# Post-norm attention and mixture-of-experts layer: gate logits with the gate weights held fixed in TensorE, transposed back inside the first layer

**Trace summary.** The page is one execution under the profiler, slowest core; times in us unless marked ns, Lnnn a source line. Parts: engine busy times, 40 slices in busy tenths (PEclk is TensorE's granted clock), DMA queues, the critical chain, the costliest instruction groups (busy, mean ns, idle before and its releaser), DMA issues.

```text
span 363.9 us, 7666 instructions
## 1 busy us (share of the span) xinstructions
PE 314.6 (86%) x2175; PEld 281.3 (77%) x2175; DVE 257.8 (71%) x1033; ACT 191.6 (53%) x423; POOL 196.7 (54%) x223
## 2 busy tenths in 40 slices
PE   3788798989999999999949999999999899999400
PEld 1354687779788798888949999999998899899300
DVE  2884779676777786755746767766666688887585
ACT  1043775853647365461314565565655456677753
POOL 4059648697564564655530444444467657585600
PEclk9988999999999999999978999999999999999755
DMA  7957426312211125222332344444369997887974
GB/s 238 369 191 257 118 59 167 96 39 88 77 68 69 62 75 168 76 91 75 126 130 66 115 136 139 128 142 126 118 154 223 263 233 186 202 213 197 303 259 161
DMA packets 31528, 54.63 MB, mean 150 GB/s; under 512 B 4897, under 2 KB 22817, under 8 KB 31489
## 3 DMA queue, kind: packets, MB, share of 16 engines
q1 hardware_dynamic: 23280, 29.82, 27.4%
q0 software_dynamic: 8208, 24.32, 23.0%
HBM read 29.73 MB, written 24.40 MB: 149 GB/s over the span
## 4 chain that ended last, share of the span: by engine, by line
PE 47%; ACT 12%; issue 12%; POOL 10%; DVE 10%; DMA 7%; SPq 2%; ACTq 0%; DVEq 0%
PE bank L1029 19%; PE bank L1051 10%; POOL rows_in L550 7%; PE bank L998 4%; PE bank L1038 4%; PE bank L913 3%; DMA rows_in<-x,slot 3%; PE bank L793 3%; ACT squares L635 3%; DMA stage<-rows_in 2%; ACT x L661 2%; POOL w2rlo L504 2%; POOL rough L523 2%; ACT hthi L677 2%; PE bank L935 2%
## 5 line engine op out<-in xcount | busy, mean ns | idle before, releaser
L586 POOL DMA_INDIRECT rows_out<-stage,place x71 | 69.0, 971 | 75.4 <-ACT stage L749 62.9
L550 POOL DMA_INDIRECT rows_in<-x,slot x64 | 64.7, 1010 | 39.5 <-DVE slot L1249 22.9
L749 ACT ACTIVATE stage<-bank,weight 128x256 f32<-128x256 f32 x71 | 29.8, 470 | 35.2 <-PE bank L1051 30.3
L1029 PE MATMUL bank<-w1hi,xthi 128*128 x142 | 39.9, 363 | 5.4 <-issue 5.2
L1342 DVE TENSOR_TENSOR xtlo<-bank,xthi 128x512 fp32r<-128x512 f32 (+1 forms) x36 | 24.3, 678 | 22.7 <-ACT xthi L681 21.7
L1029 PE MATMUL bank<-w1lo,xthi 128*128 x142 | 36.9, 341 | 0.0
L1029 PE MATMUL bank<-w1hi,xtlo 128*128 x142 | 36.9, 341 | 0.0
L734 ACT ACTIVATE stage<-bank 128x384 f32<-128x384 f32 (+1 forms) x36 | 17.5, 486 | 35.0 <-PE bank L1029 18.3
L673 ACT ACTIVATE mix<-bank 128x512 f32<-128x512 f32 x24 | 14.1, 589 | 36.3 <-PE bank L913 26.2
L913 PE MATMUL bank<-xthi,ws1hi 128*128 128x512 f32 x96 | 31.3, 407 | 0.3 <-DVE xs L1336 0.3
L935 PE MATMUL bank<-ws2hi,hthi 128*128 128x256 f32 x96 | 28.3, 295 | 2.6 <-issue 1.9
(11 more groups left out here) (236 smaller groups left out, 879.8 us busy)
## 6 DMA issues: line engine op xcount, KB each, us to landing
stage<-rows_in SPq DMA_DIRECT2D x71, 133.0 KB
xs<-rows_out POOLq DMA_DIRECT2D x12, 512.0 KB
xs<-x SPq DMA_DIRECT2D x8, 512.0 KB, 8.8
out<-xs SPq DMA_DIRECT2D x7, 512.0 KB
stage<-w_t SPq DMA_DIRECT2D x8, 384.0 KB, 4.0
rows_in<-clear SPq DMA_DIRECT2D x16, 133.0 KB
rows_out<-stage,place POOLq DMA_INDIRECT x71
stage<-w_t SPq DMA_DIRECT2D x2, 512.0 KB, 3.9
```

Of the source, the lines that this page charges most:

```text
L550: pool.indirect_dma_start(rows_in[0:E * CAP, :], bass.IndirectOffsetOnAxis(slot[:, q * G + t, k:k + 1], 0), x2[q % 2][:, t, :], None).then ...
L586: pool.indirect_dma_start(rows_out[:, :], bass.IndirectOffsetOnAxis(place[:, 2 * j + b:2 * j + b + 1], 0), by[j % 4][:, b * C:(b + 1) * C] ...
L749: ins = act.activation(by[j % 4][:, b * C:(b + 1) * C], bank_y[:, b * C:(b + 1) * C], ACT.Copy, scale=weight[:, j // 2 % 2, at_w:at_w + 1])
L1029: mm = pe.matmul(bank_h[j % 2][:, b, 0:F], bx[j % 2][:, (2 * b + k) * P:(2 * b + k + 1) * P], w[:, bass.ds(e, 1), k, :], start=(a == 0), s ...
```

**Timings so far.**

- median of three runs: 366.26 us
- the profiled execution: 365.68 us, span 363.9 us
- mean granted clock of TensorE: 0.949 of full speed
- PE busy: 314.6 us, 86%
- DVE busy: 257.8 us, 71%
- POOL busy: 196.7 us, 54%
- ACT busy: 191.6 us, 53%
- 46.2 to 64.0 us (first group): PE 16.57 of 17.80, DVE 15.90, ACT 12.23, clock 1.00
- 64.0 to 85.0 us (second group): PE 19.61 of 21.00, DVE 15.40, ACT 14.86, POOL 16.74
- 101.0 to 181.0 us (last five groups): PE 78.74 of 80.00
- ACT evicting 128x512 (L673), x24: mean 589 ns

**Reference program.**

```python
x = layernorm(x + attn(x, w_qkv, w_conv1))            # x: 2 x 2048 x 256
xf = x.reshape(-1, 256)                               # 4096 tokens
scores = softmax(xf @ gate_w.T, axis=-1)              # 8 experts
top_vals, top_idx = top_k(scores, 2)
w_dense = zeros((T, 8)).at[arange(T)[:, None], top_idx].set(top_vals)
h = einsum('td,ehd->teh', xf, W1)                     # H = 192
y, g = split(h, 2, axis=-1)
eo = einsum('teh,edh->ted', y * silu(g), W2)
z = einsum('te,ted->td', w_dense, eo) + gated_mlp(xf, Ws1, Ws2)   # shared expert, width 384
out = layernorm(x + z)
```

**Change tried.** The 16 columns of the gate (8 experts, high and low part) become the weights that PE holds, and the 512 tokens of a group stream past them: 4 matmuls of 512 columns in place of 16 of 16 columns. The result, 16 x 512, lies transposed in bank 0. ACT copies it to the tile `gated`, and PE transposes it back into bank 2 in four steps, which it does between the two halves of the first layer's step m = 0. PE's wait for `s_slot` moves to these transposes. ACT's copy stands in its queue ahead of everything else of the group. The tile for it is laid over small tiles that are used later only.

```diff
@@ -141,21 +141,22 @@
         spare = sb("spare", [P, NBK])
         place = sb("place", [P, NBK], I32)
         logits = sb("logits", [P, G, E])
+        gates = sb("gates", [P, GT])
+        gated = gates[0:2 * E]
+        ln2t = gates[:, 0:5 * NT].rearrange("p (n t) -> p n t", n=5)
         i8 = sb("i8", [P, G, 8], mybir.dt.uint32)
         sel = sb("sel", [P, K, G, E])
         chosen = sb("chosen", [P, (G + 1) * E], BF16)
         slotf = sb("slotf", [P, G, E])
         begin = sb("begin", [P, E])
         squares = sb("squares", [P, 2, C], BF16)
-        below = sb("below", [P, 4, E])
-        tanh = sb("tanh", [P, 4, E])
-        exps = sb("exps", [P, 2, 4, E])
+        below, tanh = (gates[:, n:n + 4 * E].rearrange("p (t e) -> p t e", t=4) for n in (5 * NT, 5 * NT + 4 * E))
+        exps = gates[:, 5 * NT + 8 * E:5 * NT + 16 * E].rearrange("p (n t e) -> p n t e", n=2, t=4)
         share = sb("share", [P, 2, 4])
         second = sb("second", [P, 2, 4])
         weight = sb("weight", [P, 2, 4])
         onesb = sb("onesb", [P, P], BF16)
         trib = sb("trib", [P, P], BF16)
-        ln2t = sb("ln2t", [P, 5, NT])
         ebase = sb("ebase", [P, E])
         above = sb("above", [P, E])
         under = sb("under", [P, E])
@@ -245,6 +246,7 @@
         s_x2, s_xtp, s_xhi, s_xt = sem("x2"), sem("x2t_psum"), sem("x2t_hi"), sem("x2t")
         s_rs, s_vareps = sem("ln1_rstd"), sem("ln1_var_eps")
         s_lg, s_m = sem("logits"), sem("chosen")
+        s_gt, s_gted = sem("logits_t"), sem("logits_t_copied")
         s_pos, s_slot, s_sc = sem("positions"), sem("slots"), pair("scattered")
         s_lsum, s_top8, s_idx, s_sel, s_place, s_tmp = (
             sem(f"route_{n}") for n in ("logits", "top8", "index", "masks", "places", "terms"))
@@ -690,6 +692,8 @@
             high(7)
             act.preload_act_table(ACT.Silu)
             for g in range(NG):
+                act.wait_ge(s_gt, g + 1)
+                act.activation(gated[:], banks[0][0:2 * E, :], ACT.Copy).then_inc(s_gted, 1)
                 if g == 1:
                     high(8)
                     high(9)
@@ -889,15 +893,20 @@
                     mm.then_inc(s_xtp, 1)
 
             def logits_of(g):
+                pe.wait_ge(s_xt, g + 1)
+                steps = [(xt, k) for xt in (xthi, xtlo) for k in range(KC)]
+                for a, (xt, k) in enumerate(steps):
+                    mm = pe.matmul(banks[0][0:2 * E, :], gate[:, k].rearrange("p h e -> p (h e)"), xt[:, k, :],
+                                   start=(a == 0), stop=(a == len(steps) - 1))
+                mm.then_inc(s_gt, 1)
+
+            def logits_rows(g):
                 if g:
                     pe.wait_ge(s_slot, g)
-                pe.wait_ge(s_xt, g + 1)
+                pe.wait_ge(s_gted, g + 1)
                 for t in range(G):
-                    steps = [(xt, k) for xt in (xthi, xtlo) for k in range(KC)]
-                    for a, (xt, k) in enumerate(steps):
-                        mm = pe.matmul(banks[2][:, t * 2 * E:(t + 1) * 2 * E], xt[:, k, t * P:(t + 1) * P],
-                                       gate[:, k].rearrange("p h e -> p (h e)"),
-                                       start=(a == 0), stop=(a == len(steps) - 1))
+                    mm = pe.transpose(banks[2][:, t * 2 * E:(t + 1) * 2 * E], gated[:, t * P:(t + 1) * P],
+                                      ident[0:2 * E, 0:2 * E])
                 mm.then_inc(s_lg, 1)
 
             def first_layer(g, m):
@@ -912,6 +921,8 @@
                     for a, (w, xt, k) in enumerate(steps):
                         mm = pe.matmul(bank[:], w[:, k, o:o + P], xt[:, k, :],
                                        start=(a == 0), stop=(a == len(steps) - 1))
+                    if m == 0 and h == 0:
+                        logits_rows(g)
                 mm.then_inc(s_h, 1)
 
             def places(g):
```

**Effect.** Run time went up by 0.91%.

The changed kernel is slower. Its ratio to the kernel before is 1.0091, with a 95% interval of 1.0066 to 1.0116, which on 366.26 us is +3.3 us.

The account below looks back on a forecast made before the run. PE, almost never idle in the group phase, was taken as the bound; 2.4 + 0.6 + 0.9 - 1.05 = 2.9 us of loss gave near 369.2. Forecast 369.3 us, range 367.7 to 371.2.

Parts of the forecast that it names:

- The saving per group: PE's logits in each group: four matmuls about 0.95 us plus transposes 0.45 replace 1.95; gain near 0.4 us without waits.
- The first group: PE at the transposes at 48.6, ACT's copy ending near 51.35 after its table load: about 2.4 us net lost.
- The second group: PE wants the copy at 66.5, ACT's squares end at 68.11: 2.0 us net lost, 0.6 left after PE's existing wait.
- The third to seventh groups: First layer waiting for DVE's xs: +0.3 us for each of groups four to six, -0.35 each for third and seventh.
- groups four to six: First layer waits for DVE's xs, so shorter logits give nothing and transposes cost 0.45: +0.3 us each, 0.9 in all.
- The last group: The eighth group, counted like the third and seventh as a gain: -0.35 us.

**Why the prediction was right, and which steps of it missed.**

**The cause.** The change loses because PE, which is nearly always busy while the eight groups run, needs ScalarE's copy of the logits 1.4 us after it has made them, and ScalarE, an in-order queue, reaches the copy later. In the first group it is behind a weight conversion and a table load (PE waited 2.68 us), in the second behind the squares (1.45 us). A third wait of this kind, of 1.79 us, stands in the last group, where ScalarE was idle. With the new form in the first two groups alone the kernel took 372.66 us, as much as with all eight (371.79); with all eight and only ScalarE's two copies moved ahead of that work it took 369.08 us, beside 366.38 for the kernel before, a ratio of 1.0040 against 1.0091 for the whole change. With the old form put back in the last group as well it took 368.10 us beside 367.94, a ratio of 1.0027 (0.9992 to 1.0062), clear of the 1.0066 to 1.0116 of the whole change.

**The saving per group: its parts right, its sum wrong.** I took 0.95 us for four matmuls of 512 columns and 0.45 for four transposes, against 1.95 us. The trace shows 0.93 and 0.35 to 0.41. But these terms leave 0.55 us, not the 0.4 that I wrote, nor the 0.35 that I then used; with 0.55 throughout the sum would have come to about 368.0 us in place of 369.2. Over the whole kernel PE's busy time fell by 2.9 us, 0.36 a group, with its stretches at half clock counted in. The Trainium skill (TensorE: Matmul & The Clock Gate, "Wait — 56ns, not 53.3ns?") gives 215.7 ns from start to start for 512 columns at the full clock. The trace here shows 7% more, 0.46 us for two or 230 ns each, and that is what counts for this kernel.

**The first group: the wait right, its price too small.** I forecast that the copy would end about 2.4 us too late, net. PE waited 2.68 us, and the first silu came 7.6 us after the group's first logits matmul instead of 4.9, 2.8 us later. What I left out is the clock: after the wait it fell to half, and from 52 to 56 us it averaged 0.61 where it had been 1.00. The Trainium skill (TensorE: Matmul & The Clock Gate, "What's actually happening") says that the clock is passed at 1.2 or 2.4 GHz by how busy PE has been; the trace agrees on the two levels, with 0.85 us for two matmuls against 0.46.

**The second group: 0.6 us left after slack, too small.** I let PE's old wait of 1.39 us before L805 absorb most of 2.0 us (by my own times, a copy wanted at 66.5 and there at 68.7, it is about 1.8 us once the saving is taken off). That wait did shrink, to 0.30 us. But the clock fell here as well (0.57 from 72 to 76 us). The two groups together cost 5.2 us up to the first silu of the third, where my terms gave 3.0; with small matmuls, whose results nothing uses, put into the two waits the clock stayed at 1.00 and the two groups cost 3.3 us. So a term of up to 1.9 us was missed, and of it 1.2 us, those gained by the first silu of the second group, go with the first fall of the clock. The second fall is no sure part of it: with the new form in the first two groups only, PE waited as long in the second (1.44 us), the clock stayed at 1.00 from 72 to 76 us, and the two groups cost 5.2 us all the same. And the kernel with the filled waits was no faster as a whole (372.41 us, a ratio of 1.0146), so no timed run confirms the price of the clock.

**The third to seventh groups: about right as part of the whole.** I expected +0.2 us net of groups three to seven: transposes against shorter logits, with the first layer waiting for VectorE's `xs`. In the changed kernel the time from the third group's first silu to the seventh's grew by 0.5 us, and PE's waits for `xs` in it from 0.3 to 3.2 us in all, so these waits take back what the shorter logits give. With the late copies of the first two groups taken away the same time grew by 1.9 to 2.5 us in four other kernels, though PE waited for `xs` no longer than here (2.8 to 3.1 us). The difference lies in the third group: with the new form from the third group on it took 17.5 us from its first silu to the fourth's, against 15.9 in the changed kernel and 16.4 before; from the fourth's to the seventh's the three took 49.7, 49.4 and 48.4, near the +0.9 us that I gave groups four to six. So the delay of the first two groups hid a part of the cost in the third. With the last group's copy taken away too, the timed runs leave between nothing and 2.3 us of loss.

**The last group: wrong.** I gave it a gain of 0.35 us, since ScalarE has no squares there. But its copy began 4.2 us after the end of the gate's matmuls in the changed kernel, with ScalarE idle, and PE waited before the transposes for 1.8 or 2.5 us in all four traces that have the new form in this group. In two of these four the clock then fell to 0.50, in the changed kernel's it did not. From the seventh group's first silu to the third pair of expert blocks took 34.5 to 35.8 us in the four kernels with the old form in the last group, and 37.1 to 39.5 in the four with the new. With the new form in groups three to eight the ratio was 1.0076; with the last group put back to the old form it was 0.9989. The trace of before had the sign of it: VectorE sat idle for 2.91 us before it summed the last group's logits, until a releaser that the profile can't name, and PE did not wait for it. What holds the signal up was not found.

**The total.** 369.3 us was forecast, and 1.0091 of 366.26 us is 369.6. That is closer than the terms deserve, and the closeness is luck. The saving was entered too small, the first two groups cost more, and the last group lost where I had a gain; against that, delays did not add up: the two halves of the change alone measured 1.0184 and 1.0076, the whole 1.0091. By the traces, 1.9 us of what groups three to seven cost alone vanished behind the earlier delay. That does not explain why the first two groups alone measured more than the whole. There the ratios are not quite alike: the 1.0091 rests on runs of up to 372.44 us, the 1.0184 on six runs of up to 375.20 us. By the medians of all runs the whole change costs 4.8 us (371.79 beside 367.04) and the first two groups alone 6.3 (372.66 beside 366.38), and the runs spread by 8 and 5 us.

**What to carry to other kernels.**

When a result leaves a busy engine, goes through another engine's in-order queue and comes back, look up in the timeline what stands ahead of it in that queue in each group, above all in the first ones, where set-up work still runs: here 2.9 us less work on PE cost 3.3 us. The work between handing over and taking back must cover the other engine's backlog as well as its instruction; moving two copies ahead of a table load and of the squares gave back 4.7 of the 5.2 us lost by the third group, and about half of the loss in the timed runs (1.0040 against 1.0091). And an idle stretch of a consumer that costs nothing now becomes a cost as soon as the producer has to wait for its answer.

**What the runs showed of the hardware that was not expected.**

- The same wait of PE was followed by a fall of the granted clock in one execution and not in another. After 1.45 us it averaged 0.57 over the four us from 72 us on, after 1.44 us it stayed at 1.00; after two waits of 1.79 us in the last group it stayed at 1.00 once and fell to 0.50 once, and so after two of 2.46 us. After waits of 2.68 and 2.12 us in the first group it fell both times (0.61 and 0.57). With small matmuls put into the waits of the first two groups it stayed at 1.00 there, in the one execution profiled. So the length of the wait alone does not say whether the clock falls, and a single execution does not show what a fall costs the kernel.
- In the last group ScalarE or VectorE took up the gate's results 1.5 to 4.2 us after PE's last matmul of them in every trace, for example at 171.92 us for matmuls that were over near 168.4. In the kernel before the same place shows VectorE idle for 2.91 us. In most of the traces the profile does not name the releaser, and the cause stays open.
- ScalarE's copy of 16x512 took 0.57 to 0.59 us, hardly less than the silu over 128x512 with its 589 ns before: an eighth of the partitions saved next to nothing.
